# Who sums the probabilities in attention's last item: GpSimd, VectorE and TensorE before, VectorE and TensorE after

## The chip, the cores and the metric

The kernel runs as one program on all 8 cores of a Trainium2 chip, each core on its own share of the work. Each core has TensorE (matrix products into PSUM), VectorE, ScalarE, GpSimd and SyncE (issues DMAs); they run side by side and meet only at semaphores. The metric is the device time in microseconds of the slowest core.

## The reference

Two layers follow each other on x of shape (2, 2048, 512). The first is a windowed transformer block with adaptive normalisation and a feed-forward part. The second is full attention over the 2048 tokens with a normalisation before and behind it, and it is the one of interest (cut to what matters):

```
h = _sln(hidden, w, ln_g, ln_b, Wg, bg, Wb, bb)
qkv = (h @ Wqkv.T + bqkv).reshape(B, N, num_heads, hd, 3)
energy = jnp.einsum('bhqd,bhkd->bhqk', q, k)
att = jax.nn.softmax(energy, axis=-1) / D ** 0.5
out = jnp.einsum('bhqk,bhkd->bqhd', att, v)   # heads back beside each other
out = out @ Wp.T + bp
h1 = out + hidden
h2 = _sln(h1, w, ln_g, ln_b, Wg, bg, Wb, bb)
return h2 + h1
```

There are 16 heads of 32 columns. A softmax needs, for each query, the sum over all 2048 keys of the exponentials; the change is about who forms that sum.

## The kernel before

Each core has 512 queries. Attention goes through 4 items (0 to 3) of 4 heads each, and within an item through 16 key tiles of 128 keys. Scores are computed transposed: keys on the partitions, 512 queries in the columns. For one tile and head, TensorE computes the scores (L1671) into one of three PSUM banks, and ScalarE takes the exponential (L1605) into `prob`, a ring of four buffers of 128 x (4 heads x 512). TensorE multiplies the tile of exponentials with the values (L1692) into one PSUM bank, one tile behind the scores.

The sum over keys runs over partitions and over tiles. Over partitions it needs TensorE: `add_sums` (L1676) multiplies a 128 x 2048 buffer with a constant column block, four matmuls, one for each head; I call that a group of sums. Over tiles it may be done ahead: tiles can be added elementwise into `acc`, and then one group of sums does for all of them. Tables say who takes which tile. `PE_SUMS` are the tiles that TensorE sums directly from `prob`, `DVE_SUMS` those that VectorE adds up (`add_up`, L1642), and `POOL_SUMS` the rest, which GpSimd adds up (L1584). In the last item before the change TensorE takes 6, 9, 12, 14, 15, VectorE 2 and 3, and GpSimd the other nine tiles in eight additions. A tile's buffer is free for the exponentials of the tile four later when the values' product and whoever sums it are done with it.

The order on each engine is the order in which the functions `scalar`, `vector`, `gpsimd` and `tensor` issue; nothing is reordered. On TensorE the place of tile kt holds: scores of heads 0 and 1 of kt, groups of sums for tile kt-1 and for an `acc` that is due, values of tile kt-1, scores of heads 2 and 3. In items 0 to 2 the other places are filled by look-ahead products (L1117), in item 3 from tile 4 on by the output projection's products of items 0 to 2 (L72 to L74, L1879). VectorE has, in tiles 2 to 4 of item 3, item 2's reciprocals (L1615), scaling (L1619) and split (L1628, L1630). After attention the output stage starts with a reciprocal (L1830) of the finished sums of item 3.

Of the kernel before, what the change touches and what calls it, by code (L numbers as in the profile page):

```python
# [20 lines left out]
ALU = mybir.AluOpType  # L21
# [28 lines left out]
def wait(eng, sem, value):  # L50

    if value > 0:
        eng.wait_ge(sem, value)
# [1448 lines left out]
def full_attention(nc, whole, common, dram, q_hl, k_hl, o, oh, ol, prob, acc, wp, scale, bvs, early, looks, before, T):  # L1502
# [4 lines left out]
    KT = T // P  # L1507

    ITEMS = C
    END = ITEMS - 1  # L1510
# [3 lines left out]
    RING = 4  # L1514
# [7 lines left out]
    assert LOOK_AT[-1] == len(looks.slots)  # L1522


    PE_SUMS = [(4, 6, 9, 12, 15)] * END + [(6, 9, 12, 14, 15)]
    DVE_SUMS = [()] * END + [(2, 3)]
    POOL_SUMS = [[k for k in range(KT) if k not in PE_SUMS[i] + DVE_SUMS[i]] for i in range(ITEMS)]

    POOL_AT = [sum(len(k) - 1 for k in POOL_SUMS[:i]) for i in range(ITEMS + 1)]

    POOL_END, DVE_END = KT - 1, 10
    DVE_OPS = len(DVE_SUMS[END]) - 1


# [2 lines left out]
    def pool_after(item, kt):  # L1537
        return POOL_AT[item] + max(POOL_SUMS[item].index(kt), 1)

    def dve_after(kt):  # L1540
        return max(DVE_SUMS[END].index(kt), 1)

    def count(item, per_item, done):
        return per_item * item + done

    with ExitStack() as stack:
# [6 lines left out]
        dve_done, o_scaled, oh_done = s("dve_done"), s("o_scaled"), s("oh_done")  # L1553
        score_mm, exp_done, pv_mm, pool_done, sum_mm, rec_done, o_copied, on_done = (s(n) for n in (
            "score_mm", "exp_done", "pv_mm", "pool_done", "sum_mm", "rec_done", "o_copied", "on_done"))
# [30 lines left out]
        def scalar(act):  # L1586
# [7 lines left out]
            for item, kt in tiles:  # L1594
                for h in range(HG):
                    wait(act, score_mm, count(item, U, HG * kt + h + 1))
                    if h == 0:
# [3 lines left out]
                        if of >= 0 and old in POOL_SUMS[of]:  # L1601
                            wait(act, pool_done, pool_after(of, old))
                        if of == END and old in DVE_SUMS[END]:
                            wait(act, dve_done, dve_after(old))
# [4 lines left out]
        def vector(dve):  # L1609
            def finish(item, part):  # L1610
                if part < 2:
                    at = slice(part * D // 2, (part + 1) * D // 2)
                    if part == 0:
                        wait(dve, sum_mm, count(item, 1, 1))
                    dve.reciprocal(ps_sum[:, at], ps_sum[:, at]).then_inc(rec_done, 1)  # L1615
                else:
                    wait(dve, rec_done, count(item, 2, 2))
                    wait(dve, o_copied, count(item, 1, 1))
                    dve.tensor_tensor(ps_sum, o[:], ps_sum, ALU.mult).then_inc(o_scaled, 1)  # L1619

            def split_o(g):

                if g == 0:
                    dve.wait_ge(*before.more["bias"])
                if g == 1:
                    wait(dve, score_mm, 2 * U)
                wait(dve, o_scaled, g + 1)
                dve.tensor_scalar(oh[g], ps_sum, bvs[:, g:g + 1], None, ALU.add).then_inc(oh_done, 1)  # L1628
                wait(dve, oh_done, g + 1)
                dve.scalar_tensor_tensor(ol[g], ps_sum, bvs[:, g:g + 1], oh[g].bitcast(F32), ALU.add, ALU.subtract).then_inc(on_done, 1)  # L1630

            def add_up(kt):
                mine = DVE_SUMS[END]
                wait(dve, exp_done, count(END, U, HG * (kt + 1)))
                if kt == mine[1]:

                    wait(dve, sum_mm, END)
                    first = prob[:, mine[0] % RING]
                else:
                    wait(dve, dve_done, dve_after(kt) - 1)  # L1640
                    first = acc[:, (END + 1) % 2]
                dve.tensor_tensor(acc[:, (END + 1) % 2], first, prob[:, kt % RING], ALU.add).then_inc(dve_done, 1)  # L1642

            dve.wait_ge(*before.more["cleared"])
            for n, (item, kt) in enumerate(tiles):
                looks.vector(dve, LOOK_AT[n], LOOK_AT[n + 1])
                if kt in (2, 3) and item > 0:
                    finish(item - 1, kt - 2)
                if kt == 3 and item > 0:
                    finish(item - 1, 2)  # L1650
                if kt == 4 and item > 0:
                    split_o(item - 1)
                if (item, kt) == SPLIT_W:
                    dve.wait_ge(weights.loaded[0], 16)
                    dve.tensor_copy(wp.hi[:], wp.raw[:]).then_inc(weights.hi_done, 1)
                    weights.rest_lo(dve, 0)
                if kt in DVE_SUMS[item][1:]:
                    add_up(kt)

        def tensor(pe, beside):  # L1660
            def score(item, kt, h):
                n = count(item, U, HG * kt + h)
                if n % U == 0:
                    if item in (0, 2):
                        pe.wait_ge(early.ones_back[item // 2], 32 if item == 0 else 16)
                    pe.wait_ge(looks.negmax_loaded[item % 2], 32 * (item // 2 + 1))
                if n < BANKS:

                    pe.wait_ge(before.more["v"], KT - BANKS + n + 1)
                wait(pe, exp_done, n - BANKS + 1)  # L1670
                pe.matmul(ps_st[:, n % BANKS, :], kst[item % 3][:, h, kt * P:(kt + 1) * P], qst[item % 3][:, h, :],  # L1671
                          start=True, stop=True).then_inc(score_mm, 1)

            def add_sums(rhs, start, stop):
                for h in range(HG):
                    mm = pe.matmul(ps_sum[HD * h:HD * h + HD, :], scale[:], rhs[:, h, :], start=start, stop=stop,  # L1676
                                   skip_group_check=True)
                return mm

            def sums(item, kt):  # L1680
                wait(pe, exp_done, count(item, U, HG * (kt + 1)))
                start = kt == PE_SUMS[item][0]
                if start:
                    wait(pe, on_done, item)
                return add_sums(prob[:, kt % RING], start, False)

            def values(item, kt):
                wait(pe, exp_done, count(item, U, HG * (kt + 1)))
                if kt == 0:
                    wait(pe, o_copied, item)  # L1690
                for h in range(HG):
                    mm = pe.matmul(ps_o[HD * h:HD * h + HD, :], v[kt // 8][:, item, kt % 8, HD * h:HD * h + HD], prob[:, kt % RING, h, :],  # L1692
                                   start=kt == 0, stop=kt == KT - 1, skip_group_check=True)
                mm.then_inc(pv_mm, 1)

            def finish(item):

                wait(pe, pool_done, POOL_AT[item + 1])
                add_sums(acc[:, item % 2], False, True).then_inc(sum_mm, 1)

            pe.wait_ge(*before.more["cleared"])
            pe.wait_ge(*before.more["scale"])
            for n, (item, kt) in enumerate(tiles):
                a, b = LOOK_AT[n], LOOK_AT[n + 1]
                cut = [min(a + k, b) for k in range(3)] + [b]
                old, old_kt = (item, kt - 1) if kt > 0 else (item - 1, KT - 1)
                score(item, kt, 0)
                if item == END:

                    beside(pe, kt)  # L1710
                looks.tensor(pe, cut[0], cut[1])
                score(item, kt, 1)
                if n > 0 and old_kt in PE_SUMS[old]:
                    sums(old, old_kt)
                if item == END and kt == POOL_END:
                    wait(pe, pool_done, POOL_AT[ITEMS])
                    add_sums(acc[:, END % 2], False, False)
                if item == END and kt == DVE_END:
                    wait(pe, dve_done, DVE_OPS)
                    add_sums(acc[:, (END + 1) % 2], False, False)  # L1720
                if kt == 2 and item > 0:
                    finish(item - 1)
                if n > 0:
                    values(old, old_kt)
                looks.tensor(pe, cut[1], cut[2])
                score(item, kt, 2)
                looks.tensor(pe, cut[2], cut[3])
                score(item, kt, 3)
            wait(pe, exp_done, count(END, U, U))
            add_sums(prob[:, (KT - 1) % RING], False, True).then_inc(sum_mm, 1)  # L1730
            values(END, KT - 1)
# [311 lines left out]
```

## Time and profile before

| | us |
|---|---|
| median of 3 runs | 1157.35 |
| lowest and highest of them | 1042.69, 1160.77 |
| the profiled execution | 1039.67 |
| its span (first to last instruction, core 3) | 1037.9 |
| TensorE, VectorE busy in the span | 984.4, 618.1 |
| ScalarE, GpSimd busy in the span | 426.6, 324.0 |

Item 3 takes the stretch from about 967 to 1022 us of the span. The profile is of one execution on its slowest core. A line such as L1676 is a line of the kernel before. Busy shares are no proof of a bound: the timelines, which give start and length of each group of instructions and in brackets the idle time before it with what ended it, are needed beside them. Lengths of TensorE's matmuls overlap, so the distance between two starts is used for what a group costs.

### The profile page before, as it was taken

The page shows a single profiled execution, that of the slowest core. Times are in us where ns is not written, and L with a number is a line of the kernel's source. Part 1 is how long each engine was busy: PE and PEld are TensorE (multiplying, and loading weights), DVE is VectorE, ACT ScalarE, POOL GpSimd, SP SyncE. Part 2 cuts the span into 40 slices and gives each one's busy share as a digit, 9 for nine tenths or more (in the row PEclk, how much of TensorE's full clock was granted, in tenths as well). Part 3 has the DMA queues.
Part 4 walks back from the last instruction along what each step waited for, and adds up shares of the span by engine and source line. Part 5 has one row for each costly group of instructions (what it writes and reads, how often), then busy time and mean ns, then how long its engine had stood idle before and what let it go on. Part 6 is the DMA issues. An engine that isn't in the chain of part 4 may idle for free.

```text
span 1037.9 us, 13392 instructions; the slowest of 8 cores (1032.8 to 1037.9 us)
## 1 busy us (share of the span) xinstructions
PE 984.4 (95%) x5045; PEld 718.9 (69%) x5045; DVE 618.1 (60%) x935; ACT 426.6 (41%) x1003; POOL 324.0 (31%) x217
## 2 busy tenths in 40 slices
PE   2899999999999999999999999989999999999997
PEld 2677777877877887887888788867788544444343
DVE  4887878788764454244224445427889766566604
ACT  2444444555553412221121123143431566666664
POOL 1111110121201132022002202212320398989793
PEclk9999999999999999999999999998999999999999
DMA  9805121422137301200200150295797306110101
GB/s 264 252 24 126 42 52 48 128 62 62 51 79 199 129 11 51 61 11 36 57 21 11 63 161 1 93 143 134 144 172 163 75 1 126 28 41 1 52 1 41
DMA packets 44106, 83.44 MB, mean 80 GB/s; under 512 B 4330, under 2 KB 4798, under 8 KB 43843
## 3 DMA queue, kind: packets, MB, share of 16 engines
q1 hardware_dynamic: 41636, 77.96, 29.6%
q10 hardware_dynamic: 2406, 4.63, 2.1%
q8 instruction: 40, 0.66, 0.3%
q14 instruction: 24, 0.20, 0.1%
HBM read 58.84 MB, written 15.80 MB: 72 GB/s over the span
## 4 chain that ended last, share of the span: by engine, by line
PE 80%; DVE 9%; DMA 3%; issue 2%; ACT 2%; ACTq 1%; POOL 1%; SPq 0%; POOLq 0%; DVEq 0%
PE psum L72 18%; PE psum L74 17%; PE psum L73 17%; PE psum L1117 6%; PE psum L1671 6%; PE psum L1692 6%; PE psum L1676 2%; DMA win_wqkv_raw<-in_w_qkv 2%; PE psum L711 2%; DMA all_kst<-qkv_fl 1%; PE psum L745 1%; ACTq L1192 1%; PE psum L697 1%; PE psum L724 1%; ACT win_pr L424 1%
## 5 line engine op out<-in xcount | busy, mean ns | idle before, releaser
L1136 DVE TENSOR_REDUCE all_mx<-psum 128x1 f32<-128x512 f32 x256 | 162.7, 683 | 57.1 <-PE psum L1117 56.8
L1584 POOL TENSOR_TENSOR l_acc<-l_acc,l_prob 128x2048 f32<-128x2048 f32 x34 | 157.7, 4639 | 13.4 <-ACT l_prob L1605 10.0
L1605 ACT ACTIVATE l_prob<-psum 128x512 f32<-128x512 f32 x256 | 133.6, 603 | 66.5 <-PE psum L1671 65.6
L912 ACT ACTIVATE ff_g<-psum,l_cols 128x512 f32<-128x512 f32 x64 | 44.1, 691 | 246.3 <-PE psum L74 246.3
L948 DVE CAST ff_gh<-ff_g 128x512 fp32r<-128x512 f32 x64 | 34.8, 544 | 173.6 <-ACT ff_g L912 171.1
L72 PE MATMUL psum<-l_rows_hi,l_w_lo 128*128 128x512 f32 x208 | 83.4, 401 | 0.0
L1117 PE MATMUL psum<-all_kst,all_qst 96*128 96x512 f32 x192 | 75.9, 415 | 7.5 <-DVE all_mx L1136 6.7
L72 PE MATMUL psum<-win_wqkv_hi,win_hl 128*128 128x512 f32 x192 | 80.5, 419 | 2.1 <-DVE win_hl L559 1.9
L74 PE MATMUL psum<-l_rows_hi,l_w_hi 128*128 128x512 f32 x208 | 82.0, 394 | 0.0
L73 PE MATMUL psum<-l_rows_lo,l_w_hi 128*128 128x512 f32 x208 | 82.0, 394 | 0.0
L73 PE MATMUL psum<-win_wqkv_lo,win_hh 128*128 128x512 f32 x192 | 77.0, 401 | 0.0
L74 PE MATMUL psum<-win_wqkv_hi,win_hh 128*128 128x512 f32 x192 | 77.0, 401 | 0.0
L72 PE MATMUL psum<-ff_w_hi,ff_gl 128*128 128x512 f32 x192 | 75.7, 394 | 0.0
L74 PE MATMUL psum<-ff_w_hi,ff_gh 128*128 128x512 f32 x192 | 74.9, 390 | 0.0
L73 PE MATMUL psum<-ff_w_lo,ff_gh 128*128 128x512 f32 x192 | 74.7, 389 | 0.0
L348 POOL TENSOR_TENSOR win_var<-win_ss,all_eps 128x1 f32<-128x1 f32 x20 | 7.8, 389 | 212.0 <-ACT win_sq L381 212.0
L1671 PE MATMUL psum<-all_qst,all_kst 98*128 98x512 f32 x192 | 69.8, 419 | 1.0 <-ACT l_prob L1605 1.0
L424 ACT ACTIVATE win_pr<-psum,win_negmax 128x128 f32<-128x128 f32 x128 | 45.2, 383 | 57.3 <-DVE win_negmax L585 57.3
L1692 PE MATMUL psum<-l_prob,l_v 128*32 128x512 f32 x512 | 67.6, 600 | 0.0
L1117 PEld LDWEIGHTS psum<-all_kst,all_qst 96*128 96x128 f32 x192 | 36.7, 191 | 32.8 <-DVE all_mx L1136 17.9
L1671 PEld LDWEIGHTS psum<-all_qst,all_kst 98*128 98x128 f32 x192 | 34.7, 189 | 29.3 <-ACT l_prob L1605 21.0
L904 POOL TENSOR_TENSOR ff_xo<-ff_xo,ff_xres 128x512 f32<-128x512 f32 x16 | 20.6, 1326 | 100.2 <-DVE ff_xo L999 100.2
(227 smaller groups left out, 2090.5 us busy)
## 6 DMA issues: line engine op xcount, KB each, us to landing
ff_w_raw<-in_w_ff SPq DMA_DIRECT2D x5, 1024.0 KB, 17.9
win_xres<-in_x SPq DMA_DIRECT2D x16, 256.0 KB, 3.6
x<-win_xo SPq DMA_DIRECT2D x16, 256.0 KB, 2.9
ff_xw<-x SPq DMA_DIRECT2D x16, 256.0 KB, 2.8
ff_xres<-x SPq DMA_DIRECT2D x16, 256.0 KB, 5.9
x<-ff_xo SPq DMA_DIRECT2D x16, 256.0 KB, 2.1
qkv_xw<-x SPq DMA_DIRECT2D x16, 256.0 KB, 6.5
all_kst<-qkv_fh SPq DMA_DIRECT2D x16, 256.0 KB, 7.7
```

Of the source, the lines that this page charges most:

```text
L72: pe.matmul(out, lhs[1], rhs[0], start=start, stop=False)
L73: pe.matmul(out, lhs[0], rhs[1], start=False, stop=False)
L74: return pe.matmul(out, lhs[0], rhs[0], start=False, stop=stop)
L424: e = act.activation(pr[:, h], score(h), ACT.Exp, bias=negmax[:, 4 * (h % 2) + h // 2:4 * (h % 2) + h // 2 + 1], accum_out=sums[:, h:h + 1])
L912: act.activation(g[:, c_ % 2], ps_f[c_ % 2], ACT.Gelu_apprx_tanh, bias=cols[:, COL["b_ff1"] + c_:COL["b_ff1"] + c_ + 1]).then_inc(gelu_don ...
L948: dve.tensor_copy(gh[:, p], g[:, p]).then_inc(gh_done, 1)
L1117: pe.matmul(self.bank(at), qst[0:96, h, t * P:(t + 1) * P], kst[0:96, h, block * D:(block + 1) * D], start=True, stop=True).then_inc(self. ...
L1136: dve.tensor_reduce(self.mx[:, p, col:col + 1], self.bank(at), AX.X, ALU.max).then_inc(self.done, 1)
L1584: pool.tensor_tensor(a, first, prob[:, kt % RING], ALU.add).then_inc(pool_done, 1)
L1605: act.activation(prob[:, kt % RING, h], ps_st[:, count(item, U, HG * kt + h) % BANKS, :], ACT.Exp).then_inc(exp_done, 1)
L1671: pe.matmul(ps_st[:, n % BANKS, :], kst[item % 3][:, h, kt * P:(kt + 1) * P], qst[item % 3][:, h, :], start=True, stop=True).then_inc(scor ...
L1692: mm = pe.matmul(ps_o[HD * h:HD * h + HD, :], v[kt // 8][:, item, kt % 8, HD * h:HD * h + HD], prob[:, kt % RING, h, :], start=kt == 0, st ...
```

## The change

In the last item VectorE adds up tiles 0 to 13 in thirteen additions, and GpSimd none; TensorE sums tiles 14 and 15 directly. VectorE now uses the half of `acc` that GpSimd had used for this item, and waits for item 1's sums instead of item 2's before its first addition. TensorE's group of sums from `acc` stands after the last scores, in front of the group of tile 15; the two groups from `acc` in the places of tiles 10 and 15 are gone.

```
-    PE_SUMS = [(4, 6, 9, 12, 15)] * END + [(6, 9, 12, 14, 15)]
-    DVE_SUMS = [()] * END + [(2, 3)]
+    PE_SUMS = [(4, 6, 9, 12, 15)] * END + [(KT - 2, KT - 1)]
+    DVE_SUMS = [()] * END + [tuple(range(KT - 2))]
...
-                    wait(dve, sum_mm, END)
+                    wait(dve, sum_mm, END - 1)
                     first = prob[:, mine[0] % RING]
                 else:
                     wait(dve, dve_done, dve_after(kt) - 1)
-                    first = acc[:, (END + 1) % 2]
-                dve.tensor_tensor(acc[:, (END + 1) % 2], first, prob[:, kt % RING], ALU.add).then_inc(dve_done, 1)
+                    first = acc[:, END % 2]
+                dve.tensor_tensor(acc[:, END % 2], first, prob[:, kt % RING], ALU.add).then_inc(dve_done, 1)
...
-                if item == END and kt == POOL_END:
-                    wait(pe, pool_done, POOL_AT[ITEMS])
-                    add_sums(acc[:, END % 2], False, False)
-                if item == END and kt == DVE_END:
-                    wait(pe, dve_done, DVE_OPS)
-                    add_sums(acc[:, (END + 1) % 2], False, False)
...
                 score(item, kt, 3)
+            wait(pe, dve_done, DVE_OPS)
+            add_sums(acc[:, END % 2], False, False)
             wait(pe, exp_done, count(END, U, U))
             add_sums(prob[:, (KT - 1) % RING], False, True).then_inc(sum_mm, 1)
```

TensorE's order at the end of item 3 before, from the scores in tile 14's place (L1671 scores, L1692 values, L1676 sums, L1879 the residual's product):

```order
L1671 MATMUL psum<-all_qst_51,all_kst_49 128x512 x3
L1879 MATMUL psum<-out_xres,all_ident 128x512
L1671 MATMUL psum<-all_qst_51,all_kst_49 128x512
L1676 MATMUL psum<-l_prob,all_scale 32x512 x4
L1676 MATMUL psum<-l_acc,all_scale 32x512 x4
L1692 MATMUL psum<-l_prob,l_v_74 32x512 x4
L1671 MATMUL psum<-all_qst_51,all_kst_49 128x512 x2
L1676 MATMUL psum<-l_prob,all_scale 32x512 x4
```

The same place after the change, where the line numbers are lower by one to five:

```order
L1670 MATMUL psum<-all_qst_51,all_kst_49 128x512 x3
L1874 MATMUL psum<-out_xres,all_ident 128x512
L1670 MATMUL psum<-all_qst_51,all_kst_49 128x512
L1675 MATMUL psum<-l_prob,all_scale 32x512 x4
L1691 MATMUL psum<-l_prob,l_v_74 32x512 x4
L1670 MATMUL psum<-all_qst_51,all_kst_49 128x512 x2
L1675 MATMUL psum<-l_acc,all_scale 32x512 x4
L1675 MATMUL psum<-l_prob,all_scale 32x512 x4
```

The group from `l_acc` went from in front of the values of tile 14 to behind the last two scores, next to the last group.

VectorE's order in item 3 before (L1615 and L1619 are item 2's reciprocals and scaling, L1628 and L1630 its split):

```order
L144 TENSOR_TENSOR l_wp_lo<-l_wp_raw,l_wp_hi 128x2048
L1615 RECIPROCAL psum<-psum 128x256 x2
L1619 TENSOR_TENSOR psum<-l_o,psum 128x512
L1642 TENSOR_TENSOR l_acc<-l_prob 128x2048
L1628 TENSOR_SCALAR l_o_hi_107<-psum,all_bvs 128x512
L1630 SCALAR_TENSOR_TENSOR l_o_lo_111<-psum,all_bvs,l_o_hi_107 128x512
L1830 RECIPROCAL out_rec<-psum 128x128
```

And after the change:

```order
L144 TENSOR_TENSOR l_wp_lo<-l_wp_raw,l_wp_hi 128x2048
L1641 TENSOR_TENSOR l_acc<-l_prob 128x2048
L1614 RECIPROCAL psum<-psum 128x256
L1641 TENSOR_TENSOR l_acc<-l_acc,l_prob 128x2048
L1614 RECIPROCAL psum<-psum 128x256
L1618 TENSOR_TENSOR psum<-l_o,psum 128x512
L1641 TENSOR_TENSOR l_acc<-l_acc,l_prob 128x2048
L1627 TENSOR_SCALAR l_o_hi_107<-psum,all_bvs 128x512
L1629 SCALAR_TENSOR_TENSOR l_o_lo_111<-psum,all_bvs,l_o_hi_107 128x512
L1641 TENSOR_TENSOR l_acc<-l_acc,l_prob 128x2048 x10
L1825 RECIPROCAL out_rec<-psum 128x128
```

Three additions now stand among item 2's five operations, and ten behind them; the output stage's reciprocal follows the last.

## Rows read from the trace of the kernel before

**Rows 1.** The page: span, then each engine's busy time, share, instructions.

```profile
span 1037.9 us, 13392 instructions; the slowest of 8 cores (1032.8 to 1037.9 us)
...
PE 984.4 (95%) x5045; PEld 718.9 (69%) x5045; DVE 618.1 (60%) x935; ACT 426.6 (41%) x1003; POOL 324.0 (31%) x217
```

**Rows 2.** Busy time by stretch, core 3; the first line names the columns.

```profile
core 3: us, PE busy (x) PEld busy (x) DVE busy (x) ACT busy (x) POOL busy (x), PEclk, DMA share, GB/s
...
980.00:1000.00 20.00, 20.00 (x118) 9.43 (x120) 3.71 (x3) 13.83 (x27) 16.20 (x4) 1.00 0.00 1
1000.00:1021.00 21.00, 19.78 (x118) 7.73 (x114) 0.00 (x0) 11.69 (x22) 15.96 (x5) 1.00 0.00 1
```

**Rows 3.** Timeline of TensorE: start, length, line, operation, [idle before <-releaser].

```profile
980.67 1.06 PE L1692 MATMUL psum<-l_prob,l_v 128*32 128x512 f32 x8
...
986.35 1.06 PE L1692 MATMUL psum<-l_prob,l_v 128*32 128x512 f32 x8
...
998.46 1.07 PE L1676 MATMUL psum<-l_prob,all_scale 128*32 128x512 f32 x8
999.34 1.04 PE L1676 MATMUL psum<-l_acc,all_scale 128*32 128x512 f32 x8
1000.20 1.04 PE L1692 MATMUL psum<-l_prob,l_v 128*32 128x512 f32 x8
...
1005.81 1.06 PE L1692 MATMUL psum<-l_prob,l_v 128*32 128x512 f32 x8
...
1009.67 1.04 PE L1692 MATMUL psum<-l_prob,l_v 128*32 128x512 f32 x8
...
1012.64 1.07 PE L1692 MATMUL psum<-l_prob,l_v 128*32 128x512 f32 x8
...
1015.63 1.06 PE L1676 MATMUL psum<-l_prob,all_scale 128*32 128x512 f32 x8
1016.97 1.06 PE L1676 MATMUL psum<-l_acc,all_scale 128*32 128x512 f32 x8 [0.27 <-POOL l_acc L1584]
1017.85 1.04 PE L1692 MATMUL psum<-l_prob,l_v 128*32 128x512 f32 x8
...
1020.50 1.06 PE L1676 MATMUL psum<-l_prob,all_scale 128*32 128x512 f32 x8 [0.95 <-ACT l_prob L1605]
```

**Rows 4.** Timeline of VectorE, 974 to 1022 us, same columns.

```profile
975.44 3.38 DVE L1615 RECIPROCAL psum<-psum 128x256 f32<-128x256 f32 x2 [5.80 <-PE psum L1676]
978.85 0.70 DVE L1619 TENSOR_TENSOR psum<-l_o,psum 128x512 f32<-128x512 f32 x1
980.49 2.29 DVE L1642 TENSOR_TENSOR l_acc<-l_prob 128x2048 f32<-128x2048 f32 x1 [0.94 <-ACT l_prob L1605]
982.69 0.75 DVE L1628 TENSOR_SCALAR l_o_hi<-psum,all_bvs 128x512 fp32r<-128x512 f32 x1
983.48 0.75 DVE L1630 SCALAR_TENSOR_TENSOR l_o_lo<-psum,all_bvs,l_o_hi 128x512 fp32r<-128x512 f32 x1
1021.73 0.96 DVE L1830 RECIPROCAL out_rec<-psum 128x128 f32<-128x128 f32 x1 [37.50 <-PE psum L1676]
```

**Rows 5.** Timeline of GpSimd, its additions, same columns.

```profile
962.76 11.29 POOL L1584 TENSOR_TENSOR l_acc<-l_acc,l_prob 128x2048 f32<-128x2048 f32 x2 [0.79 <-ACT l_prob L1605]
974.39 4.57 POOL L1584 TENSOR_TENSOR l_acc<-l_prob 128x2048 f32<-128x2048 f32 x1 [0.34 <-ACT l_prob L1605]
...
1012.35 4.57 POOL L1584 TENSOR_TENSOR l_acc<-l_acc,l_prob 128x2048 f32<-128x2048 f32 x1 [0.20 <-ACT l_prob L1605]
```

**Rows 6.** Timeline of ScalarE, two groups of exponentials, same columns.

```profile
991.55 2.06 ACT L1605 ACTIVATE l_prob<-psum 128x512 f32<-128x512 f32 x4 [1.59 <-PE psum L1671]
...
1011.18 2.16 ACT L1605 ACTIVATE l_prob<-psum 128x512 f32<-128x512 f32 x4 [1.69 <-PE psum L1671]
```

**Rows 7.** VectorE by form: names, shapes, count; busy us, mean ns; idle.

```profile
L144 DVE TENSOR_TENSOR l_w_lo<-l_w_raw,l_w_hi 128x2048 fp32r<-128x2048 f32 x6 | 13.7, 2289 | 6.5 <-ACT l_w_hi L139 6.5
...
L144 DVE TENSOR_TENSOR l_wp_lo<-l_wp_raw,l_wp_hi 128x2048 fp32r<-128x2048 f32 x1 | 6.5, 6546 | 0.0
```

More of the change, by code:

```diff
@@ L1522, in full_attention @@
     assert LOOK_AT[-1] == len(looks.slots)
-    PE_SUMS = [(4, 6, 9, 12, 15)] * END + [(6, 9, 12, 14, 15)]
-    DVE_SUMS = [()] * END + [(2, 3)]
+    PE_SUMS = [(4, 6, 9, 12, 15)] * END + [(KT - 2, KT - 1)]
+    DVE_SUMS = [()] * END + [tuple(range(KT - 2))]
     POOL_SUMS = [[k for k in range(KT) if k not in PE_SUMS[i] + DVE_SUMS[i]] for i in range(ITEMS)]
-    POOL_AT = [sum(len(k) - 1 for k in POOL_SUMS[:i]) for i in range(ITEMS + 1)]
-    POOL_END, DVE_END = KT - 1, 10
+    POOL_AT = [sum(max(len(k) - 1, 0) for k in POOL_SUMS[:i]) for i in range(ITEMS + 1)]
     DVE_OPS = len(DVE_SUMS[END]) - 1
```

## The prediction

> **What bounds the kernel now.** First the page: TensorE is busy 984.4 us of a span of 1037.9, every other engine at most 60% [rows 1]. Only attention's last item (item 3 in the code's counting from 0) is touched, so I read that stretch. The windows show TensorE busy 20.00 of 20.00 us and then 19.78 of 21.00, at a granted clock of 1.00 (the 2.4 GHz level), GpSimd 16.20 and 15.96, ScalarE 13.83 and 11.69, VectorE 3.71 and 0.00 [rows 2]. So VectorE is nearly empty where GpSimd is nearly full. Busy TensorE is not yet proof that its work sets the time, so I read the timeline tile by tile: the four products with the values (L1692, shown as x8, since each 512-column product has two records) close each key tile, and the distance from one such group to the next is what a tile takes [rows 3]. From 980 us on, two places of that timeline have an idle TensorE: 0.27 us on GpSimd's last addition before the group at 1016.97, and 0.95 us on the last exponentials before the group at 1020.50 [rows 3]. VectorE's timeline shows it idle for 37.50 us up to the reciprocal at 1021.73, which the group at 1020.50 releases [rows 4]: what comes before that group is the path, and all that follows it (17.4 us to the end of the span) is unchanged code.
>
> **TensorE loses four groups of sums.** The item had seven: tiles 6, 9, 12, 14, 15, VectorE's sum in tile 10's place, GpSimd's in tile 15's. Three remain: 14, VectorE's, 15.
> - Tiles without a group of sums: from the values at 980.67 to those at 986.35 there are two, 5.68 us, 2.84 each. From 986.35 to 1005.81 there are six tiles with three groups of sums among them (tile 6, tile 9, VectorE's): 19.46 us. Six at 2.84 are 17.04, so three groups cost 2.42 us, 0.81 each [rows 3].
> - The group for tile 12: the tile that ends with the values at 1009.67 takes 3.86 us from 1005.81, the one after it, without sums and with the same extra product (L1879), 2.97 us from 1009.67 to 1012.64. The difference is 0.89; two adjacent groups of sums stand 0.88 and 0.86 apart (998.46, 999.34, 1000.20) [rows 3]. I take 0.86.
> - The place of GpSimd's sum: the group for tile 14 starts at 1015.63, so TensorE was free of it 0.88 later, at 1016.51; the next group starts at 1016.97 and takes 0.88 until the values at 1017.85 [rows 3]. Wait 0.46 and group 0.88: 1.34 us leave the path in front of the values of tile 14.
> - VectorE's sum comes back after the last scores. There TensorE waits 0.95 us for the last two exponentials anyway [rows 3], and a group needs 0.88, so it fits in with 0.07 to spare: cost 0. If that idle time were gone it would cost 0.88.
>
> Together 2.42 + 0.86 + 1.34 = **4.62 us**. With each of the three at 0.88 in place of 0.81 it would be 4.8.
>
> **VectorE gains twelve additions (one becomes thirteen).** The trace has one such addition, of two tiles of exponentials: 2.29 us, with GpSimd idle [rows 4]. What it doesn't show is the form that adds in place into the sum. Nearest rows: six other 128x2048 two-input operations on VectorE at a mean of 2289 ns, and one of 6546 ns [rows 7]. GpSimd did both forms, and both took 4.57 us [rows 5], so adding in place cost nothing extra there. I take 2.29 plus 0.04 from one to the next (982.69 + 0.75 to 983.48 is such a step [rows 4]), and keep 6.55 as the upper end; the lower end is 2.28, nothing in the trace being faster.
> The slow one, l_wp_lo, ran right after 959.6 while GpSimd was in the two additions that start at 962.76 and take 11.29 us, 5.65 each against 4.57 alone [rows 5, 7]. In item 3 GpSimd now has no addition: its last one of item 2 ends at 974.05, and VectorE's first cannot start before 974.39, when tile 1's exponentials were there [rows 5]. So 2.29 it is.
> The Trainium skill (SBUF — State Buffer, § Who interferes with whom) says that a VectorE instruction with two SBUF inputs and a GpSimd instruction that reads SBUF exclude each other, the later one blocked for the whole of the other. By that rule the first addition would lose time only if GpSimd's last one ran late, at most one addition of GpSimd's, and the sum stays at 4.62 as long as it doesn't; the slow l_wp_lo row agrees with it.
>
> The schedule: between 974.39 and the end VectorE also has 3.38 + 0.70 + 0.75 + 0.75 = 5.58 us of item 2's work [rows 4], now with additions in between. Addition 1 ends 976.7, the reciprocals and the scaling and additions 2 and 3 end 985.4, the split 986.9, addition 4 at 989.2, then one per 2.33: 5 at 991.6, 7 at 996.2, 9 at 1000.9, 11 at 1005.5, and from there it waits for each tile. Tile 13's exponentials were there at 1012.35 when GpSimd started [rows 5]; 3.28 earlier is 1009.1, so addition 13 ends at 1011.4. TensorE wants the sum 0.95 before the last group, which moves from 1020.50 to 1015.9 [rows 3], so at 1014.9. Slack 3.5 us: the new wait costs nothing.
> Three more parties wait on VectorE. The exponentials of tile kt reuse the buffer of tile kt-4 and wait for its addition, as ScalarE did for GpSimd's. The tightest is tile 8: its first exponential is the third of the four from 991.55 [rows 6], 992.6, less 0.81 is 991.8, against addition 4 at 989.2: 2.6 us. Item 2's reciprocals and split now end about 2.7 us later (986.9 against 984.2); the products that read them stand in the place of tile 10, over ten microseconds on, and the group of sums that overwrites the same PSUM tile is now tile 14's. Nothing of it is on the path. GpSimd loses eight additions of some 4.6 us and gains nothing, so no DMA or later step is queued behind it but one small memset. No DMA moves.
>
> **The sum.** The profiled execution took 1039.67 us around its span of 1037.9. Less 4.62: **1035.0 us**. The three runs shown have a median of 1157.35 and a lowest of 1042.69; this trace belongs to an execution near the lowest, 0.3% under it. Nothing in the change reaches what makes a run 11% longer, so my number is for executions like the profiled one.
>
> **Rivals.**
> - *The groups of sums only filled time in which TensorE would have waited for ScalarE.* For it: the tile is also a loop from score to exponential to score, in three PSUM banks, and weight loads fill only 9.43 of 20 us [rows 2]. The gain would be the 1.34 at the end: 1038.3. Against it: the tiles with sums took 0.81 to 0.89 us longer than those without, one for one, so without a group the tile really is shorter [rows 3]. Chance 0.09. The Trainium skill (Perfetto Trace Analysis, § Identifying the Most-Contended Engine) says not to judge TensorE's headroom by its matmul busy share, but by useful work and weight-load share; by that the stretch would have much room, and removing matmuls need not shorten it.
> - *VectorE becomes the bound.* From 974.39 to 1014.9 are 40.5 us; less 5.58, 34.9 for thirteen additions: the point where TensorE starts to wait is 2.69 us each. At 3.04 the whole 4.6 are eaten. Above that the kernel is slower: at 3.5, 51.1 us of work against 40.5, so 1045.6; at GpSimd's 4.57, 65.0 against 40.5, so 1059.5; at 6.55, 90.7, so 1085.2. It needs something that slows a two-input VectorE operation while GpSimd is idle; seven rows at 2.29 speak against it, one at 6.55 beside GpSimd for it, and back-to-back additions over 25 us beside a full TensorE are not in the trace. Chance 0.08: 0.03 for a part of the gain lost, 0.05 for slower than before, of it 0.02 beyond 2%.
> - *The change doesn't take effect:* the printed orders show the groups gone and twelve additions more, so I give it nothing.
>
> **Numbers.** Forecast 0.80, first rival 0.09, second 0.08, unnamed 0.03, about evenly to either side. Two executions of one kernel differ by 0.3% here (1039.67 and 1042.69), 3.0 us. Low: 1039.67 - 4.8 - 3.0 = 1031.9, rounded to 1031.5. High: the first rival and the same 3.0, 1041.3; with the small part of VectorE's case, 1042. Two percent, about what a measurement of this kernel can tell from no change, is 20.8 us: faster than 1018.9 takes more than all seven groups and waits are worth, 0.01; slower than 1060.5 needs additions over 4.6 us, 0.02; within, 0.97.
>
> **What the new profile would show.** Three groups of sums in item 3, the last two adjacent or with a wait on exponentials between them; tiles of 2.8 to 2.9 us from tile 3 to 11; thirteen VectorE additions of 2.29; no wait of TensorE on VectorE's sum or of ScalarE on an addition; the stretch from item 3's first values to the reciprocals at the end 4.6 us shorter. I am wrong in the sizes if tiles of 2.84 turn out longer, and in the direction if additions take over 3 us or TensorE waits for the last one.

## The result

The changed kernel takes a median of 1037.66 us (7 runs, 1036.52 to 1121.7), the kernel before 1042.91 (7 runs with the three shown at first). The ratio is 0.9954, 95% interval 0.994 to 0.9967: 4.8 us faster, 0.5%, within two percent. Measured once more on another occasion the ratio was 0.9969, 0.9955 to 0.9984, which is 3.2 us. The ratios leave out runs in which one die's cores had a lower TensorE clock; that is why 1157 us, the first median of the kernel before, plays no part in them.

The profiled execution of the changed kernel took 1038.86 us, only 0.8 less than that of before (1039.67). Two executions of an 8-core program are not alike outside the changed stretch. Item 3's first values (L1692 before, L1691 now) started between 966.5 and 971.7 us on the eight cores before, and between 968.6 and 975.0 now, all in unchanged code. So I compare the stretch from there to the output stage's first reciprocal, on every core, by the starts of the groups:

```
start to start, us           before (8 cores)   after (8 cores)   moved
values of tile 0 to 5        14.61 to 14.67     14.61 to 14.66      0.0
tile 5 to 11 (six tiles)     19.45 to 19.47     16.90 to 16.92     -2.55
tile 11 to 12                3.86               2.99 to 3.00       -0.87
tile 12 to 13                2.97               2.99 to 3.00       +0.03
tile 13 to 14                5.19 to 5.21       3.87 to 3.88       -1.33
tile 14 to the reciprocal    3.87 to 3.89       3.87 to 3.88        0.0
the whole stretch            49.98 to 50.04     45.26 to 45.30     -4.73
```

The profile's page of the changed kernel, its slowest core (7), answers to [rows 1]:

```profile
span 1037.1 us, 13336 instructions; the slowest of 8 cores (1031.0 to 1037.1 us)
...
PE 983.7 (95%) x5013; PEld 719.4 (69%) x5013; DVE 645.0 (62%) x947; ACT 425.9 (41%) x1003; POOL 288.4 (28%) x209
```

TensorE's busy time hardly moved (984.4 to 983.7 on another core), VectorE's rose by 27 us, GpSimd's fell by 36. TensorE's timeline after, answering to [rows 3]:

```profile
986.79 1.07 PE L1691 MATMUL psum<-l_prob,l_v 128*32 128x512 f32 x8
...
989.61 1.07 PE L1691 MATMUL psum<-l_prob,l_v 128*32 128x512 f32 x8
...
1006.53 1.07 PE L1691 MATMUL psum<-l_prob,l_v 128*32 128x512 f32 x8
...
1009.52 1.06 PE L1691 MATMUL psum<-l_prob,l_v 128*32 128x512 f32 x8
...
1012.52 1.06 PE L1691 MATMUL psum<-l_prob,l_v 128*32 128x512 f32 x8
...
1015.51 1.07 PE L1675 MATMUL psum<-l_prob,all_scale 128*32 128x512 f32 x8
1016.39 1.04 PE L1691 MATMUL psum<-l_prob,l_v 128*32 128x512 f32 x8
1017.36 0.73 PE L1670 MATMUL psum<-all_qst,all_kst 98*128 98x512 f32 x2
1018.02 1.07 PE L1675 MATMUL psum<-l_acc,all_scale 128*32 128x512 f32 x8
1019.03 1.07 PE L1675 MATMUL psum<-l_prob,all_scale 128*32 128x512 f32 x8
```

From 989.61 to 1006.53 are six tiles without a group of sums, 16.92 us, 2.82 each; the last plain one ahead of them (986.79 to 989.61) is 2.82 too. The values of tile 14 stand 0.88 behind the group at 1015.51, with no wait. VectorE's group at 1018.02 starts right behind the last two scores and the last group 1.01 later, when the exponentials are there. VectorE's timeline after, answering to [rows 4]:

```profile
977.65 2.29 DVE L1641 TENSOR_TENSOR l_acc<-l_prob 128x2048 f32<-128x2048 f32 x1 [4.70 <-ACT l_prob L1604]
979.86 1.76 DVE L1614 RECIPROCAL psum<-psum 128x256 f32<-128x256 f32 x1
981.52 2.27 DVE L1641 TENSOR_TENSOR l_acc<-l_acc,l_prob 128x2048 f32<-128x2048 f32 x1
...
989.75 19.05 DVE L1641 TENSOR_TENSOR l_acc<-l_acc,l_prob 128x2048 f32<-128x2048 f32 x8
1009.18 2.29 DVE L1641 TENSOR_TENSOR l_acc<-l_acc,l_prob 128x2048 f32<-128x2048 f32 x1 [0.38 <-ACT l_prob L1604]
1012.18 2.29 DVE L1641 TENSOR_TENSOR l_acc<-l_acc,l_prob 128x2048 f32<-128x2048 f32 x1 [0.70 <-ACT l_prob L1604]
1020.26 0.96 DVE L1825 RECIPROCAL out_rec<-psum 128x128 f32<-128x128 f32 x1 [5.79 <-PE psum L1675]
```

The first addition starts 2.65 us behind item 3's first values (975.00 on this core), where GpSimd's stood 2.70 behind them before; the last ends at 1014.47, 3.5 us before TensorE's group at 1018.02, and TensorE shows no wait on it.

### The profile page after: what moved, and what is told of

It reads as the page before. It is cut to its first block, busy times and chain, and to the rows that moved or that the text cites. A ratio compares the mean times of both kernels' runs of the same rounds, so it can differ in the third digit from the quotient of the medians.

```text
span 1037.1 us, 13336 instructions; the slowest of 8 cores (1031.0 to 1037.1 us)
## 1 busy us (share of the span) xinstructions
PE 983.7 (95%) x5013; PEld 719.4 (69%) x5013; DVE 645.0 (62%) x947; ACT 425.9 (41%) x1003; POOL 288.4 (28%) x209
## 4 chain that ended last, share of the span: by engine, by line
PE 81%; DVE 9%; DMA 4%; issue 2%; ACT 2%; SPq 1%; POOLq 0%; POOL 0%; DVEq 0%; ACTq 0%
PE psum L72 18%; PE psum L74 17%; PE psum L73 17%; PE psum L1117 7%; PE psum L1670 6%; PE psum L1691 6%; PE psum L1675 2%; DMA win_wqkv_raw<-in_w_qkv 2%; DMA all_kst<-qkv_fl 2%; PE psum L711 2%; PE psum L697 1%; PE psum L745 1%; PE psum L724 1%; ACT win_pr L424 1%; DVE win_qkr L615 1%
## 5 line engine op out<-in xcount | busy, mean ns | idle before, releaser
L1136 DVE TENSOR_REDUCE all_mx<-psum 128x1 f32<-128x512 f32 x256 | 162.6, 683 | 55.7 <-PE psum L1117 55.5
L1583 POOL TENSOR_TENSOR l_acc<-l_acc,l_prob 128x2048 f32<-128x2048 f32 x27 | 125.7, 4655 | 7.6 <-ACT l_prob L1604 4.7
L1691 PE MATMUL psum<-l_prob,l_v 128*32 128x512 f32 x512 | 67.7, 601 | 0.0
L72 PE MATMUL psum<-l_rows_hi,ff_w_lo 128*128 128x512 f32 x128 | 50.0, 391 | 0.0
```

Of the source, the lines that this page charges most:

```text
L72: pe.matmul(out, lhs[1], rhs[0], start=start, stop=False)
L1136: dve.tensor_reduce(self.mx[:, p, col:col + 1], self.bank(at), AX.X, ALU.max).then_inc(self.done, 1)
L1583: pool.tensor_tensor(a, first, prob[:, kt % RING], ALU.add).then_inc(pool_done, 1)
```

## The experiments

Each was read on the same stretch, from item 3's first values to the first reciprocal of the output stage, on all eight cores; one microsecond is 0.1% of the run, less than what times alone can tell.

**VectorE's group of sums back in front of the values of tile 14** (e1_group_early).

```
+                if item == END and kt == KT - 1:
+                    wait(pe, dve_done, DVE_OPS)
+                    add_sums(acc[:, END % 2], False, False)
                 if kt == 2 and item > 0:
...
-            wait(pe, dve_done, DVE_OPS)
-            add_sums(acc[:, END % 2], False, False)
             wait(pe, exp_done, count(END, U, U))
```

> The changed kernel with VectorE's group of sums back in tile 15's place, in front of the values of tile 14, where GpSimd's had stood. My theory: behind the last scores the group fills time in which TensorE waits for the last exponentials, in front of the values it is on the path and costs its 0.88 us. From item 3's first values to the first reciprocal of the output stage the changed kernel takes 45.28 us on every core; I expect 46.15, all of it between the values of tile 13 and those of tile 14 (3.87 becomes 4.75), and about 0.95 us of waiting in front of the last group. Rival, that the place doesn't matter since the sum would be waited for anyway: 45.3.

Measured: 46.13 to 46.16, tile 13 to 14 in 4.74. TensorE's timeline of this kernel:

```profile
1012.71 1.06 PE L1675 MATMUL psum<-l_prob,all_scale 128*32 128x512 f32 x8
1013.59 1.04 PE L1675 MATMUL psum<-l_acc,all_scale 128*32 128x512 f32 x8
1014.45 1.04 PE L1691 MATMUL psum<-l_prob,l_v 128*32 128x512 f32 x8
...
1017.09 1.06 PE L1675 MATMUL psum<-l_prob,all_scale 128*32 128x512 f32 x8 [0.94 <-ACT l_prob L1604]
```

The wait for exponentials in front of the last group is back at 0.94. The place alone is worth 0.86 us: behind the last scores the group lies in a wait that is there anyway.

**The kernel before without four of its groups of sums, GpSimd's work kept** (e2_groups_left_out).

```
-                start = kt == PE_SUMS[item][0]
+                start = kt == (PE_SUMS[item][0] if item < END else 14)
...
-                if n > 0 and old_kt in PE_SUMS[old]:
+                if n > 0 and old_kt in PE_SUMS[old] and (old < END or old_kt > 12):
...
-                if item == END and kt == DVE_END:
-                    wait(pe, dve_done, DVE_OPS)
-                    add_sums(acc[:, (END + 1) % 2], False, False)
```

> The kernel before, without the groups of sums of tiles 6, 9 and 12 and of VectorE's sum in item 3; these tiles are then missing from the sum. GpSimd keeps its eight additions. My theory: the tiles get as short as in the changed kernel (six tiles 16.9 us in place of 19.46, the next 3.0 in place of 3.86), but GpSimd has no room: its additions 4, 5, 7, 8 end at the same time as before, 10, 11 and 13 follow back to back, so its sum is there about 0.8 us earlier while TensorE wants it 3.4 earlier. The stretch from item 3's first values to the output stage's reciprocal goes from 50.0 to 49.2, with about 3 us of waiting for GpSimd. Rival, that dropping the groups alone gives the gain and GpSimd's additions move up with the tiles: 46.6.

Measured: 49.37 to 49.39 on seven cores, 51.28 on core 5. The tiles are as short as expected (16.90 and 2.99), but tile 13 to 14 takes 7.95. Timelines of TensorE and GpSimd of this kernel, core 5:

```profile
1012.06 1.07 PE L1676 MATMUL psum<-l_prob,all_scale 128*32 128x512 f32 x8
1016.14 1.06 PE L1676 MATMUL psum<-l_acc,all_scale 128*32 128x512 f32 x8 [3.02 <-POOL l_acc L1584]
...
983.21 32.88 POOL L1584 TENSOR_TENSOR l_acc<-l_acc,l_prob 128x2048 f32<-128x2048 f32 x7 [4.41 <-ACT l_prob L1605]
```

TensorE waits 3.02 us where it waited 0.27, and GpSimd's seven additions run back to back for 32.88 us (4.70 each). Of the 3.4 us that the groups give back, 0.6 arrive. So taking groups from TensorE needs GpSimd's replacement as well: this half of the change is worth little by itself. The other half by itself (GpSimd's tiles to VectorE, TensorE's groups kept) was not run.

**The same three tiles given to VectorE, GpSimd kept** (e8_both).

```
-    PE_SUMS = [(4, 6, 9, 12, 15)] * END + [(6, 9, 12, 14, 15)]
-    DVE_SUMS = [()] * END + [(2, 3)]
+    PE_SUMS = [(4, 6, 9, 12, 15)] * END + [(14, 15)]
+    DVE_SUMS = [()] * END + [(2, 3, 6, 9, 12)]
...
-    POOL_END, DVE_END = KT - 1, 10
+    POOL_END, DVE_END = KT - 1, 15
```

> The kernel before with tiles 6, 9 and 12 given to VectorE in place of TensorE (VectorE 2, 3, 6, 9, 12; TensorE 14, 15; GpSimd its nine), VectorE's group of sums behind GpSimd's in tile 15's place. TensorE has three groups fewer, and everything is summed. My theory: with the groups merely left out the stretch was 49.38, since GpSimd's sum was late; here VectorE's group adds 0.86 in that place and each of three VectorE additions holds GpSimd up by 1.1 to 2.3 us: 53.5 to 57, slower than before (50.0). Rival, that GpSimd isn't held up: 50.2.

Measured: 57.1 to 58.5, above the expected 53.5 to 57 and 7 to 8.5 us slower than before. The additions of tiles 6, 9 and 12 took 4.01 to 5.86 us in place of 2.29 on core 1, GpSimd's seven 38.36 us in place of 32.88, and the exponentials of tile 12's place waited for a buffer (tile 11 to 12 in 6.2 to 6.8 us, which I had not counted). GpSimd's three additions beside VectorE's took 6.42 to 6.45 us, 1.86 more than alone, so each VectorE addition did hold it up. By the expectation's own terms that gives 49.38 + 5.5 + 0.86 = 55.7 us. The 1.4 to 2.7 us above it come with TensorE's clock: it waited 4.51 to 4.86 us for GpSimd's sum, and on core 1 the granted clock from 1023.53 to 1026.95, where the two groups stand, was 0.50, the 1.2 GHz level. Adding VectorE beside a loaded GpSimd lost here; replacing GpSimd gained.

**GpSimd loaded beside VectorE** (e3_gpsimd_beside): four additions behind its own.

```
+            wait(pool, sum_mm, END)
+            for n in range(4):
+                wait(pool, pool_done, POOL_AT[ITEMS] + n)
+                pool.tensor_tensor(acc[:, 0], acc[:, 0], acc[:, 0], ALU.add).then_inc(pool_done, 1)
```

> The changed kernel with four additions of 128x2048 on GpSimd in item 3, over the half of acc that nobody reads any more, starting when item 2's sums are done. They stand for a GpSimd that still has work. My theory: beside GpSimd a VectorE addition with two inputs from SBUF waits for GpSimd's addition to end, as the one row of 6.55 us suggests; four of VectorE's additions take 6 to 7 us in place of 2.3, the first of them less, together some 15.8 us, less the 3.5 that VectorE has to spare: the stretch from item 3's first values to the output stage's reciprocal goes from 45.3 to about 57.6, most of it in the tiles 5 to 11, whose exponentials wait for buffers. The Trainium skill (SBUF — State Buffer, § Who interferes with whom) says the same of the pair: the later one is blocked for the whole of the other. Rival, that the two only slow each other a little: 45.3 to 48.

Measured: 50.7 to 52.1, between the two theories. Timelines of GpSimd and VectorE of this kernel, core 6:

```profile
974.29 4.62 POOL L1587 TENSOR_TENSOR l_acc<-l_acc 128x2048 f32<-128x2048 f32 x1 [1.43 <-PE psum L1679]
...
977.03 4.02 DVE L1645 TENSOR_TENSOR l_acc<-l_acc,l_prob 128x2048 f32<-128x2048 f32 x1
...
984.59 5.53 POOL L1587 TENSOR_TENSOR l_acc<-l_acc 128x2048 f32<-128x2048 f32 x1
...
988.02 4.24 DVE L1645 TENSOR_TENSOR l_acc<-l_acc,l_prob 128x2048 f32<-128x2048 f32 x1
...
990.20 5.53 POOL L1587 TENSOR_TENSOR l_acc<-l_acc 128x2048 f32<-128x2048 f32 x1
...
992.37 5.50 DVE L1645 TENSOR_TENSOR l_acc<-l_acc,l_prob 128x2048 f32<-128x2048 f32 x1
```

VectorE's additions end at 981.05, 992.26 and 997.87. GpSimd's end at 978.91, 990.12 and 995.73, each time 2.14 us earlier. So VectorE gets through its two inputs only when GpSimd's instruction has ended, and then needs about its usual time: the two engines don't meet only at semaphores. The slow VectorE operation of the kernel before shows the same. The prediction gave GpSimd's two additions beside it 5.65 us each, the mean; taken one by one they are 4.72 and 6.42 (GpSimd and VectorE, core 3 of the kernel before):

```profile
962.76 4.72 POOL L1584 TENSOR_TENSOR l_acc<-l_acc,l_prob 128x2048 f32<-128x2048 f32 x1 [0.79 <-ACT l_prob L1605]
963.09 6.55 DVE L144 TENSOR_TENSOR l_wp_lo<-l_wp_raw,l_wp_hi 128x2048 fp32r<-128x2048 f32 x1
967.63 6.42 POOL L1584 TENSOR_TENSOR l_acc<-l_acc,l_prob 128x2048 f32<-128x2048 f32 x1
```

VectorE's ends at 969.64, 2.16 behind GpSimd's first at 967.48, and GpSimd's next is 1.85 longer than alone. In this experiment GpSimd pays less, 5.53 in place of 4.57; its additions here read one tile twice, and whether that is the reason is not shown.

What I had wrong is the sum: a VectorE addition waits only for what is left of GpSimd's, and item 2's reciprocals, scaling and split ran beside it, so four additions lost 1.7, 1.0, 2.0 and 3.2 us, not 4 each, 7.9 together. The stretch grew by 5.5 to 6.8. A part of that is again TensorE's clock, for which this expectation had no term. On core 6, where the stretch is 52.1, TensorE waited 0.77 and 2.25 us for late exponentials, and then:

```profile
core 6: us, PE busy (x), PEclk, DMA share, GB/s
1000.00:1005.00 5.00, 5.00 (x16) 0.50 0.00 0
```

On core 5, where the stretch is 50.7, the waits are the same and the clock in that window is 0.72.

The Trainium skill (SBUF — State Buffer, § Who interferes with whom) has the pair as an exclusive lock held for a whole instruction; VectorE's side of this trace agrees, with its 2.14 behind GpSimd's end, and so does GpSimd's in the kernel before, which paid 1.85 us for VectorE's 2.16, while here GpSimd's next one was lengthened by only 0.96. This is the slower outcome that the prediction gave to additions over 3.04 us, and here it took a busy GpSimd.

**Ten more operations on VectorE** (e5_extra_512 with 512 columns, e10_extra_1024 with 1024), one behind each addition of tiles 3 to 12. The edit with 512 columns (the other adds `acc[:, 0, 0:2]` to itself, into `acc[:, 0, 2:4]`):

```
                 dve.tensor_tensor(acc[:, END % 2], first, prob[:, kt % RING], ALU.add).then_inc(dve_done, 1)
+                if 3 <= kt < KT - 3:
+                    wait(dve, extra_done, kt - 3)
+                    dve.tensor_tensor(acc[:, 0, 2 + kt % 2, :512], acc[:, 0, 0, :512], acc[:, 0, 1, :512], ALU.add).then_inc(extra_done, 1)
```

> The changed kernel with ten more VectorE additions of 128x512 into a part of acc that nobody reads, one behind each addition of tiles 3 to 12, some 0.6 us each. My theory: VectorE has 3.5 us to spare up to the moment when TensorE wants its sum; ten extras of 0.64 are 6.4 us and take away its waits too, so the sum comes about 1.9 us after TensorE wants it: the stretch goes from 45.28 to 47.2 and the group of VectorE's sum waits 1.9 us. Rival, that VectorE was the bound already or that the ring of buffers ties it to the tiles: 6 us more, 51. Rival on the other side, that it is still hidden: 45.3.

> As the kernel with ten extra VectorE additions of 128x512, with 128x1024 each. There the addition and its extra took 2.80 us together (2.20 from the addition's start to the extra's, 0.60 back), the tile 2.82, the last addition ended 0.18 before TensorE wanted it, and nothing was lost. Here an extra takes 1.13, the pair 3.33. My theory: ten pairs take 5.3 us more, of which 0.18 is to spare: the stretch goes from 45.3 to 50.4, and tiles 8 to 11 get longer, since ScalarE waits for buffers. Rival, that the slack is larger than the trace shows: under 48.

Measured for 512 columns: 45.27 to 45.31, no loss at all; I had expected 47.2. Timelines of VectorE and TensorE of this kernel:

```profile
1023.64 2.28 DVE L1642 TENSOR_TENSOR l_acc<-l_acc,l_prob 128x2048 f32<-128x2048 f32 x1
1025.84 0.68 DVE L1645 TENSOR_TENSOR l_acc<-l_acc 128x512 f32<-128x512 f32 x1
1026.44 2.28 DVE L1642 TENSOR_TENSOR l_acc<-l_acc,l_prob 128x2048 f32<-128x2048 f32 x1
...
1028.90 1.07 PE L1679 MATMUL psum<-l_acc,all_scale 128*32 128x512 f32 x8
```

The last addition ends at 1028.72, 0.18 before TensorE's group. An addition and its extra take 2.80, where I had counted 2.33 + 0.64 = 2.97. The error is in how operations follow each other: the changed kernel's eight additions in a row take 19.05 us, so (19.05 - 2.29) / 7 = 2.39 from one to the next, because each waits for its predecessor's result; the extra, which doesn't, starts 2.20 behind the addition and the next addition 0.60 behind the extra. So an extra of 0.68 costs 0.41.

Measured for 1024 columns: 51.6 to 52.1; expected 50.4. TensorE's timeline of this kernel, core 5:

```profile
1013.35 1.07 PE L1679 MATMUL psum<-l_prob,all_scale 128*32 128x512 f32 x8
...
1020.65 1.93 PE L1679 MATMUL psum<-l_acc,all_scale 128*32 128x512 f32 x8 [4.70 <-DVE l_acc L1642]
1022.35 1.93 PE L1679 MATMUL psum<-l_prob,all_scale 128*32 128x512 f32 x8
```

And its windows, which give the granted clock as PEclk:

```profile
core 5: us, PE busy (x), PEclk, DMA share, GB/s
1015.00:1020.60 5.60, 0.94 (x6) 0.82 0.00 0
1020.60:1024.40 3.80, 3.75 (x20) 0.50 0.01 4
```

TensorE waits 4.70 us for VectorE's sum, and in the stretch behind it the granted clock is 0.50, the 1.2 GHz level: the two groups stand 1.70 apart in place of 0.86 to 1.01, and from the first of them to the reciprocal are 3.80 us, where the kernel with 512 columns has 2.24. That is 1.56 more, and 50.4 + 1.56 is within what was measured. On core 5 of the kernel with the groups left out a wait of 3.02 us was followed by the same, and its stretch was 1.9 longer. The tiles did not get longer up to tile 11 (16.90 to 16.92): the ring of buffers had more room than I gave it. Only near the end does ScalarE wait for additions (0.82, 1.16 and 1.27 us on core 5, from 1007 us on), and from tile 12 to tile 14 are 7.3 us in place of 6.9; the rest of the loss stands behind tile 14.

**VectorE adds up tile 14 too** (e6_vector_to_14): one group of sums fewer.

```
-    PE_SUMS = [(4, 6, 9, 12, 15)] * END + [(KT - 2, KT - 1)]
-    DVE_SUMS = [()] * END + [tuple(range(KT - 2))]
+    PE_SUMS = [(4, 6, 9, 12, 15)] * END + [tuple(range(15, KT))]
+    DVE_SUMS = [()] * END + [tuple(range(15))]
...
+            wait(pe, on_done, END)
             wait(pe, dve_done, DVE_OPS)
-            add_sums(acc[:, END % 2], False, False)
+            add_sums(acc[:, END % 2], True, False)
```

> The changed kernel with VectorE adding up tiles 0 to 14, TensorE summing only tile 15 directly: one group of sums fewer. My theory: the last addition starts when tile 14's exponentials are there, at 1015.2 in the time of the changed kernel's trace, and ends at 1017.5; TensorE would want it at 1017.1 and waits 0.4; the last group starts at 1018.4 in place of 1019.03. Stretch 44.7 in place of 45.28, ratio to the kernel before 0.995 (0.6 us under the changed kernel). Rival, that the hand-over from ScalarE through VectorE to TensorE at the end costs more than the group: 45.5 to 46.5.

Measured: 44.68 to 44.72; ratio 0.9962, 0.9924 to 1.0, where 0.995 was expected: the times do not tell this kernel from the changed one, the stretch does. TensorE's timeline of this kernel:

```profile
1013.26 1.07 PE L1691 MATMUL psum<-l_prob,l_v 128*32 128x512 f32 x8
1014.26 0.73 PE L1670 MATMUL psum<-all_qst,all_kst 98*128 98x512 f32 x2
1015.37 1.07 PE L1675 MATMUL psum<-l_acc,all_scale 128*32 128x512 f32 x8 [0.37 <-DVE l_acc L1641]
1016.22 1.07 PE L1675 MATMUL psum<-l_prob,all_scale 128*32 128x512 f32 x8
```

The wait for VectorE is 0.37 us, as worked out.

**The last of these additions in two halves** (e9_last_in_halves, and again as r2_halves_again).

```
+                if kt == mine[-1]:
+                    for half in range(2):
+                        wait(dve, exp_done, count(END, U, HG * kt + 2 * half + 2))
+                        wait(dve, dve_done, DVE_OPS - 1)
+                        part = slice(2 * half, 2 * half + 2)
+                        dve.tensor_tensor(acc[:, END % 2, part], acc[:, END % 2, part], prob[:, kt % RING, part], ALU.add).then_inc(dve_done, 1)
+                    return
```

> VectorE adds up tiles 0 to 14 and the last addition is done in two halves of two heads each, the first as soon as heads 0 and 1 of tile 14 are there. My theory: with one addition TensorE waited 0.37 us for it; the first half starts right behind addition 13, the second ends at 1016.9 in the time of the changed kernel's trace, before TensorE wants it (1017.1), so the wait goes: stretch 44.4 (44.71 with one addition, 45.28 in the changed kernel, 50.0 before), ratio to the kernel before 0.9945. Rival, that a second wait and operation costs as much as it saves: 44.7.

> The changed kernel once more, beside the kernel with VectorE's tiles 0 to 14 and the last addition in halves, on one chip. Expected ratio to the kernel before 0.9954, the stretch from item 3's first values to the output stage's reciprocal 45.28 us. Rival, that the first result of 0.9954 was partly chance: 0.998 or more.

> The kernel with VectorE's tiles 0 to 14 and the last addition in halves once more. By its trace it is 0.84 us shorter than the changed kernel in that stretch (44.44 against 45.28), so a ratio of 0.9946 is expected where the changed kernel has 0.9954. Rival, that what follows the stretch gives it back: the same ratio as the changed kernel.

Measured: 44.41 to 44.45 and 44.41 to 44.46; ratio 0.9905 (0.9837 to 0.9973) and, beside the changed kernel on one chip, 0.9939 (0.9924 to 0.9953), the changed kernel there 0.9969 (0.9955 to 0.9984) with a stretch of 45.27 to 45.32. So the changed kernel's stretch came again as expected and its ratio did not quite: 0.9954 lies just outside, and 0.998, where the rival began, inside. What is missing is not in the stretch. TensorE's timeline of this kernel, core 5:

```profile
1015.69 1.06 PE L1682 MATMUL psum<-l_acc,all_scale 128*32 128x512 f32 x8
1016.70 1.07 PE L1682 MATMUL psum<-l_prob,all_scale 128*32 128x512 f32 x8
```

There is no wait on VectorE in front of either group. The stretch is 0.84 us shorter than the changed kernel's on every core, which is all that is shown of the cause. The times differ by 3 us, more than that: what follows the stretch took 15.8 to 17.1 us in that execution (six cores under 16) and 16.6 to 17.6 in the changed kernel's beside it. Since that part varies from execution to execution, see below, I don't count its 1 us for the halves.

## Why the prediction was right, and where its steps missed

- **The groups of sums are on the path**: right. Three groups were put at 2.42 and gave 2.55, since the plain tile is 2.82 and not 2.84; tile 12's was put at 0.86 and gave 0.87.
- **GpSimd's group and the wait for it**: put at 1.34, gave 1.33.
- **VectorE's group at the end costs nothing**: right, and shown by moving it back (+0.86).
- **The sum**: 4.62 put, 4.73 measured on the trace, 4.8 by the ratio. The forecast of 1035.0 is 2.7 us under the measured median because it started from an execution 3.2 us under the median of the kernel before; the ratio that it meant, 0.9956, is the one measured the first time (0.9954) and lies at the edge of the second measurement (0.9955 to 0.9984). The time alone would not have borne the forecast out: 1037.66 lies nearer to the first rival's 1038.3 than to 1035.0, and the range held both. What speaks for the mechanism is the stretch.
- **VectorE's schedule**: one term missed. The additions were put 2.33 apart and are 2.39, so it caught up a little later than I worked out; nothing hung on it, with 3.5 us to spare. GpSimd's two additions beside the slow VectorE row were read as 5.65 us each and are 4.72 and 6.42; the conclusion, that an idle GpSimd means 2.29, held.
- **The ring**: no wait of ScalarE on an addition, as forecast; but the expectation that it binds first under more load failed with 1024 columns and held with GpSimd loaded; with GpSimd kept it bound where I had not expected it.
- **The first rival**, that the groups only fill time which TensorE would wait anyway, is refuted: the tiles without them are shorter by what the groups took, in the changed kernel and with the groups left out. Where weight loads filled 9.43 of 20 us [rows 2], dropping matmuls shortened the stretch all the same.
- **The second rival**, VectorE as the bound, was priced too low where it comes true: at 3.33 us for an addition and its extra the same arithmetic gives 50.4, 0.4 us slower than before, and the stretch was 1.6 to 2.1 us slower, since TensorE ran on at the lower clock level behind its wait, a term that the prediction did not have.

## What to carry to other kernels

Count what a group of matmuls costs by the distance between starts of tiles with and without it, and not by busy time; here that gave every term to 0.13 us. Before work moves from a busy GpSimd to an idle VectorE, ask whether GpSimd is then idle: here the move gained 4.7 us where it was, and sharing the work lost 7.1 to 8.5. Where a wait of TensorE grows by some microseconds, price TensorE's clock behind it as well: here it cost some 1.2 to 2.7 us where it fell. And put work that is not urgent into a wait that stands there anyway: moving two lines was worth 0.86 us.

## What the runs showed of the hardware that I had not expected

- Two additions of which the second needs the first's result start 2.39 us apart, though one lasts 2.29 and an operation that doesn't need it starts after 2.20. The Trainium skill (VectorE: DVE Perf Modes, § The DRAIN you can't avoid) states that a semaphore after each of eight copies cost nothing extra. Here the measured difference is 0.19 us for each addition that waits; no run has the same addition without its wait.
- After a wait of 4.70 us TensorE ran on at the lower clock level on all eight cores, on core 5 for at least 3.80 us; so it did after waits of 4.51 to 4.86 us, and with GpSimd loaded after waits of 0.77 and 2.25 us, 5.6 us apart. After waits of 3.00 to 3.02 us one core of eight did so.
- What follows the first reciprocal's start is unchanged code and took 15.99 to 17.60 us on the eight cores of the one profiled execution before, and 15.83 to 17.53 after. The last four matmuls of the output stage carry the whole of this difference: without them it is 13.8 us on every core of both. Their length goes with the granted clock: 2.06 us on core 5 and 3.03 on core 7 of the changed kernel, and 3.77 at a clock of 0.50 on core 5 of the kernel before:

```profile
1027.50 2.06 PE L1898 MATMUL psum<-out_shift,out_ones 1*128 1x512 f32 x4 [1.18 <-DVE out_ln L1843]
core 5: us, PE busy (x), PEclk, DMA share, GB/s
1027.50:1029.56 2.06, 2.06 (x4) 0.93 0.62 237
...
1030.70 3.03 PE L1898 MATMUL psum<-out_shift,out_ones 1*128 1x512 f32 x4 [1.18 <-DVE out_ln L1843]
core 7: us, PE busy (x), PEclk, DMA share, GB/s
1030.70:1033.73 3.03, 3.03 (x4) 0.63 0.46 174
```

The granted clock falls behind the start of the first of them on these two cores, earlier on core 7. Both had TensorE busy for 8.84 of the 10.50 us ahead, and why one falls earlier is open. The difference of up to 1.7 us between cores is over a third of the whole gain, and a reason to read such a change on its stretch. The mean over the cores was 16.5 us before and 17.1 and 17.0 in two executions after; with one trace of the kernel before it stays open whether the change itself moves this, and takes back half a microsecond of what the stretch gains.
